# One more half batch of a table summed densely, two fewer slots of gathered rows, and later places for their sums

**Trace summary.** The page is one execution under the profiler, slowest core; times in us unless marked ns, Lnnn a source line. Parts: engine busy times, 40 slices in busy tenths (PEclk is TensorE's granted clock), DMA queues, the critical chain, the costliest instruction groups (busy, mean ns, idle before and its releaser), DMA issues.

```text
span 612.4 us, 16380 instructions
## 1 busy us (share of the span) xinstructions
PE 551.7 (90%) x6686; PEld 425.3 (69%) x6686; DVE 446.1 (73%) x444; ACT 406.6 (66%) x511; POOL 472.7 (77%) x372
## 2 busy tenths in 40 slices
PE   3859999999999999999999995999795999969658
PEld 3747777777787877787778874778674778745223
DVE  5885689699799798897997956997782898451020
ACT  3765788788789697887886873886682797520002
POOL 6887888888788888887887887888887888777710
PEclk9999999999999999999999996999988899979969
DMA  6231424343323334242332332333331243651100
GB/s 184 51 107 28 138 56 123 92 108 108 86 77 107 81 81 137 77 127 71 101 109 81 79 107 58 105 107 84 79 105 28 78 110 115 158 116 26 27 8 1
DMA packets 27371, 53.94 MB, mean 88 GB/s; under 512 B 8787, under 2 KB 9811, under 8 KB 27348
## 3 DMA queue, kind: packets, MB, share of 16 engines
q1 hardware_dynamic: 15828, 41.82, 21.9%
q0 software_dynamic: 11520, 11.82, 10.1%
HBM read 53.61 MB, written 0.00 MB: 88 GB/s over the span
## 4 chain that ended last, share of the span: by engine, by line
POOL 46%; PE 19%; DVE 16%; issue 14%; ACT 3%; DMA 1%; POOLq 0%; SPq 0%; DVEq 0%; ACTq 0%
POOL rows L300 46%; PE ps_sum L697 9%; PE ps_sum L707 4%; DVE rest L381 3%; DVE onehot_h L400 3%; DVE counts L411 3%; DVE onehot_q L402 2%; PE ps_count L665 2%; PE ps_count L766 2%; ACT onehot_h L535 2%; DVE lo L386 1%; PE ps_sum L794 1%; DVE counts L341 1%; DVE bag_rows L456 1%; DMA idx_in<-in_r_idx 1%
## 5 line engine op out<-in xcount | busy, mean ns | idle before, releaser
L300 POOL DMA_INDIRECT rows<-in_L_rec_emb,idx_rows x360 | 471.1, 1309 | 111.2 <-issue 109.1
L697 PE MATMUL ps_sum<-counts,hi_mid 128*128 128x258 fp8e3 x2254 | 286.6, 282 | 13.0 <-DVE index_h L369 7.4
L697 PEld LDWEIGHTS ps_sum<-counts,hi_mid 128*128 128x128 bf16 x2254 | 212.5, 98 | 80.0 <-issue 33.4
L553 ACT ACTIVATE counts<-ps_count 128x490 int32<-128x490 f32 (+1 forms) x276 | 158.2, 686 | 51.1 <-PE ps_count L665 44.9
L707 PE MATMUL ps_sum<-counts,lo 128*64 128x258 fp8e3 x2254 | 157.1, 289 | 0.0
L707 PEld LDWEIGHTS ps_sum<-counts,lo 128*64 128x64 bf16 x2254 | 123.3, 112 | 18.8 <-issue 6.1
L411 DVE CAST counts<-ps_count 128x490 int32<-128x490 f32 x138 | 83.1, 646 | 55.8 <-PE ps_count L665 50.3
L545 ACT ACTIVATE hi_mid<-rest 128x896 bf16<-128x896 bf16 x84 | 80.3, 956 | 54.3 <-DVE rest L381 54.1
L535 ACT ACTIVATE onehot_h<-onehot_h,worth 128x4312 bf16<-128x4312 bf16 x23 | 89.5, 3889 | 29.7 <-DVE onehot_h L400 29.7
L386 DVE TENSOR_TENSOR lo<-rest 128x896 bf16<-128x896 f32 x84 | 91.7, 1092 | 2.9
L381 DVE TENSOR_TENSOR rest<-values 128x896 f32<-128x896 f32 x84 | 91.1, 1084 | 0.7
(11 more groups left out here) (50 smaller groups left out, 92.3 us busy)
## 6 DMA issues: line engine op xcount, KB each, us to landing
values<-in_L_rec_emb SPq DMA_DIRECT2D x84, 448.0 KB, 4.2
rows<-in_L_rec_emb,idx_rows POOLq DMA_INDIRECT x360
counts<-in_L_rec_W SPq DMA_DIRECT2D x2, 768.0 KB, 10.0
w<-in_L_rec_W SPq DMA_DIRECT2D x1, 512.0 KB
counts<-in_L_rec_W SPq DMA_DIRECT2D x1, 512.0 KB, 13.4
idx_in<-in_r_idx SPq DMA_DIRECT2D x1, 480.0 KB, 3.8
idx_in<-in_r_idx SPq DMA_DIRECT2D x1, 160.0 KB, 2.5
bias<-in_L_rec_b SPq DMA_DIRECT2D x1, 2.0 KB
```

Of the source, the lines that this page charges most:

```text
L300: nc.gpsimd.indirect_dma_start(rows[:, g % SLOTS, j, :], None, emb_rows, bass.IndirectOffsetOnAxis(ap=idx_rows[:, t - TG0, n, j:j + 1].bit ...
L553: last = nc.scalar.activation(counts[hb][:, :, 2 * s * BS + g:2 * (s * BS + n) - 1 + g:2], count_bank(t, hb, s)[g][:, 0:n * CH].rearrange( ...
L697: nc.tensor.matmul(ps_sum[hb][:, 0:BH], hi_mid[:, k, c, :, :].rearrange("p a d -> p (a d)"), count_bytes[hb][:, k * PC + c, 0:F, :], start ...
```

**Old kernel.**

| what | value |
|---|---|
| time, median of three (lowest to highest) | 611.51 us (611.51 to 611.92) |
| the profiled execution's own time | 614.21 us |
| span of the profile | 612.4 us, mean granted clock of PE 0.961 |
| busy PE / DVE / ACT / POOL | 551.7 / 446.1 / 406.6 / 472.7 us |
| L300, gathers on POOL | x360, 471.1 us, 1309 ns each |
| L697, PE, table high and middle parts by counts | x2254, 286.6 us |
| L707, PE, table low part by counts | x2254, 157.1 us |
| L665, PE, counting | x1978, 62.3 us |
| L456, DVE, sums of slots | x16 of `bag_rows` and x2 of `split_rows`, 42.8 us |
| chain that ended last, by line | POOL L300 46%, PE L697 9% |

**Reference program.**

```python
def reference(r_idx, emb, W0, b0, W1, b1, W2, b2):      # r_idx 512 x 16 x 20, emb 16 x 12500 x 64
    pooled = jax.vmap(lambda w, i: w[i].mean(axis=1), in_axes=(0, 1), out_axes=1)(emb, idx)
    cat = pooled.reshape(B, -1)                          # 512 x 1024
    h = jax.nn.relu(cat @ W0 + b0)                       # 1024 -> 512
    h = jax.nn.relu(h @ W1 + b1)                         # 512 -> 256
    out = h @ W2 + b2                                    # 256 -> 1
    return out[:, 0]
```

**Change tried.** The constant `NH`, the number of halves summed densely, goes from 23 to 24, so `XB` (slots gathered for the split table) goes from 2 to 0 and `NG` (slots in all) from 18 to 16. With `XB` at 0 the code for `split_rows` is not run, and W0 is loaded into the counts of the other half batch, once half 22 is summed. `slot_sums_in` has a new line.

```diff
-    NH = 2 * TD - 1
+    NH = 2 * TD
     C = (T - TD) // 2
     BH0 = B // 2
     XB = BT // 2 * (2 * TD - NH)
@@
     def slot_sums_in(u):
-        return [g for g in range(NG) if min(-(-(29 * g + 16) // 22), NH) == u]
+        return [g for g in range(NG) if min(-(-66 * g // 41), NH) == u]
```

**Predicted.** POOL's gathers were taken to bound the second half of the kernel before. Half 23 at 530 us, its 18.5 us (to 548), 19.6 and 21.5 us give a 589.3 us span, less 0.9: 588.5 us, range 582 to 597 us.

**Effect.** The kernel now needs 4.2% less time.

The changed kernel takes 587.19 us (median of 4 runs, 586.72 to 587.49) against 611.71 us for the kernel before on the same chip. The ratio is 0.9584, with a 95% interval of 0.9546 to 0.9622: about 4% faster.

A forecast was written before the change was run, and what follows sets the result against it.

The forecast's parts named there:

- The second half of the kernel before is bound by POOL's gathers: Second half of the kernel before: DVE sums slots faster than POOL fills them, waiting six times, 73.0 us in all.
- DVE's waits cost the dense work some 21 us: Dense work up to half 22: at its own pace half 22 would start near 508 us, but started at 529.7 us.
- The price named for the last slot at the end: End of the kernel before: the last slot, landing at 586.14 us, cost about 12 us more.
- With sums 1.6 halves apart DVE waits for no rows: DVE's slot sums: new places some 34 us apart, against about 32 us a slot takes POOL, so no wait for rows.
- every slot is ready 20 us ahead: Slots before DVE's sums: each should have landed 20 us or more before DVE wants it.
- where the prediction had it: Landing of the sixteenth slot: near 540 us, as before (540.69 us), with the last gathers 1.25 us apart.
- Half 23 starts at 67.7 us plus 11 tables of 42.0 us, at 530 us: Dense work: half 1 starts at 67.7 us, the same place recurs every 42.0 us, so half 23 starts at 530 us.
- The last half takes 18.5 us, the bags and 40 matmuls 19.6 us, the rest 21.5 us: From half 23 to the end: 18.5 us without counting, 19.6 us turning bags twice and 40 matmuls, 21.5 us remaining layers.
- The strongest way to slower: Late dense work slows by itself: half 22 still starts at 530 us, ending about 614 us; slower had chance 0.02.
- The time stands 0.9 us under the span: Whole kernel: measured time 0.9 us under the span, as before, turning a 589.3 us span into 588.5 us.
- the sum: Whole kernel: the forecast span of 589.3 us, from half 23's start and the stretches behind it.

**Why the prediction was right, and which terms of it were off.**

The change was forecast to take the kernel from 611.5 to 588.5 us (582 to 597 us); it takes 587.19 us.

The main cause, outright: DVE's program summed gathered slots (each the rows of 128 bags of one table) before POOL had filled them. Its waits for rows, 73.0 us in six places, held up the dense work of PE by 23.6 us up to half 22, the last one before, and then PE's last layers. The change ends both, and it takes both of its parts. With the later places alone (23 dense halves and 18 slots as before) half 22 starts at 506.5 instead of 529.7 us, but POOL's 360 gathers still land last, at about 583 us, and the kernel takes 612.5 us (ratio 0.9988, 0.9972 to 1.0004). With the 24th dense half and 40 gathers fewer alone, DVE still waits 34.3 us for rows in four places, and the kernel takes 615.8 us (ratio 1.0035, 1.0020 to 1.0051). Together they give 0.9584. With the old places and the new split, but only 14 of the 20 rows gathered so that they land in time, the kernel takes 586.5 us; so it is the wait for rows that costs the 25 us, and not where the sums stand or how close together. Where they stand costs less: with every sum of the changed kernel moved to an even half it takes 582.4 us, 4.8 us less.

Point by point:

- *The second half of the kernel before is bound by POOL's gathers, and DVE's waits cost the dense work some 21 us.* Borne out: half 22 started at 529.73 us before and at 506.14 us after, 23.6 us earlier. The size was 2.6 us low, for the reason under the pace below. The price named for the last slot at the end, about 12 us, was right too: PE idled 12.7 us for it.
- *With sums 1.6 halves apart DVE waits for no rows.* Borne out: 0.1 us of idle time ahead of 16 sums. That every slot is ready 20 us ahead was too much for the last two, counted from the landing of their last row. Slot 14 landed at 509.3 us, and DVE took it at 527.8 us, a lead of 18.6 us. Slot 15, whose last gather was issued at 534.67 us, landed at 540.5 us, where the prediction had it (near 540 us), and DVE took it at 546.12 us: a lead of 5.6 us. It cost nothing, since PE then had 17.33 us of first-layer matmuls to do.
- *Half 23 starts at 67.7 us plus 11 tables of 42.0 us, at 530 us.* This is the term that was off most: it starts at 526.8 us. The start at 67.7 us was hardly off (half 1 starts some 0.4 us later; over the six kernels measured that start goes from 66.9 to 68.4 us, and no run was made to show why), but 42.0 us is not the pace of every table. It was read from tables which had a slot sum in their odd half. Tables without one take 41.2 us: the chain shows both, and with all sums moved to even halves every table takes 41.2 us and the kernel 582.4 us. The cause is DVE's load: in the second half of a table it splits four table pieces and in the first three, so a sum there makes the next one-hots late, and PE waits 4.5 us for them in all. In the changed kernel halves 5, 7, 9, 13, 15 and 17 pay for their sums, three tables at 42.0 us and three at 42.2 us; the other five of the eleven run at 41.2 to 41.3 us. Five times 0.75 us, less the 0.5 us of the three at 42.2 us and less the later start, are the 2.9 us that the half starts ahead of 529.7 us. Half 21 has a sum too and pays nothing; DVE makes no one-hots in half 22 behind it.
- *The last half takes 18.5 us, the bags and 40 matmuls 19.6 us, the rest 21.5 us.* They took 18.3, 19.2 and 21.3 us (526.82 to 545.12 to 564.27 to 585.6 us), 0.8 us less in all. The granted clock stays at 1.00 throughout. Before, it was 0.63 in the stretch from 575 to 590 us, most of which PE spent idle.
- *The strongest way to slower: half 22 starts at 530 us with the change too, because the dense work slows by itself.* Refuted by the later places alone, which bring it to 506.5 us with the same gathers. But the price of that case was well judged: with the new split alone, where the waits remain, half 22 starts at 528.9 us and the span is 614.5 us, against the 614 us named.
- *The time stands 0.9 us under the span.* This had the wrong sign: it stands 1.6 us above it (587.19 against 585.6 us). The 0.9 us came from setting the median of three executions, 611.51 us, against the span of another, slower one, 612.4 us; that execution's own time was 614.21 us, 1.8 us above its span, and after it is 587.38 against 585.6 us, again 1.8 us.

So the mechanism held, and the closeness of the number is in part luck. The span came out 3.7 us below the sum (585.6 against 589.3 us), and the wrong sign of the last term gave back 2.5 us of it, which leaves 1.3 us.

**What to carry to other kernels.**

A consumer that takes a slow producer's buffers in a fixed program order must be placed by the producer's pace and not by its own: read when each buffer lands, and give each sum a place behind it. If the consumer also serves the engine that sets the time, one sum too early stops three engines, here DVE, PE and ACT, while a sum too late only makes the producer wait. With 14 of the 20 rows gathered POOL waited 55.0 us for DVE, and it cost nothing; a producer that has no time to spare could not afford that. And where work can be moved between a bound producer and another engine, moving it and re-placing its consumers belong together; tried one at a time, neither was worth anything here (ratios 0.9988 and 1.0035 to the kernel before).

**What the runs showed of the hardware.**

A gather takes POOL 0.94 us when DVE is idle or in a slot sum, and up to three times that beside DVE's operations with two inputs in SBUF. From the timeline of the changed kernel:

```profile
480.34 2.38 DVE L400 TENSOR_TENSOR onehot_h<-number,index_h 128x4312 bf16<-128x4312 bf16 x1
480.70 2.84 POOL L300 DMA_INDIRECT rows<-in_L_rec_emb,idx_rows  x1 [0.30 <-issue]
...
482.64 3.08 DVE L402 TENSOR_TENSOR onehot_q<-number,index_q 128x5632 bf16<-128x5632 bf16 x1
...
483.84 2.70 POOL L300 DMA_INDIRECT rows<-in_L_rec_emb,idx_rows  x1 [0.30 <-issue]
...
485.64 2.40 DVE L456 TENSOR_REDUCE bag_rows<-rows 128x64 f32<-128x1280 f32 x1
...
486.84 0.94 POOL L300 DMA_INDIRECT rows<-in_L_rec_emb,idx_rows  x1 [0.30 <-issue]
```

Both long gathers end 0.8 us behind the DVE operation that they overlap (483.54 and 482.72, 486.54 and 485.72 us), and the one beside the slot sum takes 0.94 us. Over 480 to 528 us the gathers start 1.66 us apart; with DVE idle they start 1.25 us apart. The Trainium skill, "SBUF — State Buffer", section "Who interferes with whom", says that a DVE instruction with two SBUF inputs contends with a GpSimd instruction that reads SBUF, and that `tensor_reduce` never contends on trn2; a gather reads its indices from SBUF, and the trace agrees with both (2.84 and 0.94 us). So the dense work itself slows the gathers, and POOL caught up only while DVE stood still. No run here took the overlap away by itself.

The load of W0, 2 MB on SP's queue, seems to hold up gathers in flight. In the kernel before it was issued from 529.84 us; the last gather of slot 15 was issued at 531.12 us, and DVE could sum the slot at 540.69 us, 9.6 us later. In the changed kernel W0 was issued from 526.86 us, the last gather at 534.67 us, and the slot landed 5.9 us later. With the new split and the old places, where W0 is loaded a half later, it was 2.4 us (535.48 to 537.88 us). That W0 is the cause was only read from these traces and has no run of its own; slot 14 of the changed kernel took 5.0 us with no W0 under way.

PE's granted clock was lower after a wait of PE: it was 0.50 between 372 and 380 us in the kernel before, in which 6.88 us of idle PE end, and 1.00 in the changed kernel in the same stretch. Two rows of the timeline of the kernel before, and that stretch of it (the seventh figure is the clock):

```profile
375.75 1.41 PE L665 MATMUL ps_count<-onehot_h,onehot_q 60*128 60x98 bf16 x30 [6.88 <-DVE counts L411]
377.08 4.42 PE L707 MATMUL ps_sum<-counts,lo 128*64 128x258 fp8e3 x42
```

```profile
372.00:380.00 8.00, 4.25 (x58) 3.61 (x60) 7.70 (x9) 2.57 (x5) 6.08 (x7) 0.50 0.27 64
```

0.50 is 1.2 of 2.4 GHz. The Trainium skill, "TensorE: Matmul & The Clock Gate", section "What's actually happening", names the same two levels. For this kernel it means that a wait on PE costs more than its own length: the 42 matmuls of L707 behind it took 4.42 us instead of the 2.67 us that the same 42 take at a clock of 1.00.
